# A Perceiver layer on one core: reordering VectorE's denominators, statistics and variances within a step, with one semaphore for sigma and 1/sigma

## The chip, the cores and the metric

The kernel runs on one core of one Trainium2 chip. TensorE (PE) multiplies into PSUM, VectorE (DVE) and ScalarE (ACT) read PSUM and SBUF, GpSimd (POOL) reads and writes SBUF, and SyncE (SP) issues transfers. The metric is device time in microseconds. Three runs of the kernel before took 1099.19, 1103.33 and 1101.31 us, median 1101.31. A comparison of two kernels here can tell about 0.5% from no change.

## The reference, cut to what matters

Nearly all of the time is the first layer, a cross-attention of 128 latents to 12544 context rows with 16 heads of 64. In the reference:

```python
ctx = layernorm(context, ln_c_w, ln_c_b)
kv = ctx @ Wkv
k, v = jnp.split(kv, 2, axis=-1)
attn = jnp.einsum('bhnd,bhsd->bhns', q, k) * scale
attn = jnp.clip(attn, -11.0, 11.0)
attn = jax.nn.softmax(attn, axis=-1)
out = jnp.einsum('bhns,bhsd->bhnd', attn, v)
```

A self-attention over the 128 rows with LoRA weights and a linear layer with fp8 weights follow; they take the last 50 us and are not touched.

## The kernel before, in words

**Tiling.** The 12544 context rows are 98 tiles of 128, handled as 49 pairs. There are two passes over them, each for eight heads, so 98 pair bodies (`pair(p, i, phase)`, the running pair is `gp`), each with two steps, b = 0 and b = 1; the running step is `g`. Every engine has its own `pair` function and runs it for the same pairs; in each pass pair 0 and the pairs from 41 on are written out, and pairs 1 to 40 are a hardware loop of four pairs a turn. Nothing schedules the work: each engine's order is the order of the code, and semaphores (`wait_ge`, `then_inc`) tie the engines together.

**One step on PE.** For step g + 1 the value product (6 matmuls, each operand split in a high and a low part, lines 456 to 458), the two halves of the scores (6 matmuls each, same lines), then for step g the weighted sum `weighted_sum` (8 matmuls, L495). The weighted sum of step g waits for `s_plo` (probabilities, low part) and `s_vlo` (values, low part). This text calls it W.

**One step on ACT.** `p_high` (L802, the high part of the probabilities, after the clip), `v_high` (L788), two `exps` (L795), and in b = 0 `d_high` (L857), the high part of the key differences for pair gp + 2. `d_high` waits for `s_row`, the arrival of that pair's sigma row.

**One step on DVE.** In b = 0 `difference` (L958) for pair gp + 3, in b = 1 `d_low` (L948) for pair gp + 2, which waits for `d_high`; then `p_low` (L968), `v_low` (L953), `add_den` (L977, the softmax denominators) and `clip` (L964) for step g + 1. In the first pass b = 0 also has the statistics of the two tiles of pair gp + 3: `ctx_stats` (L937) twice, `ctx_aggr` (L940) twice and `ctx_veps` (L944).

**The sigma path, first pass only.** `ctx_veps` gives variance + eps of pair gp + 3. On it POOL computes (`ctx_rstd`) sigma into `sig_all` (L405), 1/sigma into `c_rstd` (L406) and 1/sigma into `rstd_all` (L407). SP then copies sigma of the pair into one row of the `diff` tile by two transfers of 128 numbers (`sigma_row`, L313), which `d_high` of that pair waits for, one pair body later. SP's queue holds per pair: `load_rows` and `load_columns` for pair gp + 4, then `sigma_row` for pair gp + 3. In the second pass POOL only copies 1/sigma back (L411), and SP waits for neither.

**Extra work.** The written-out pairs 41 to 44 of the first pass build the second pass's matrices (extra PE products, ACT copies and the DVE lines 1084 and 990). Pair 41 of the second pass inverts the first pass's denominators (`inverse`, L1104, and `normalised`, L1110, on DVE; `denominators_0`, L635, on PE).

Of the kernel before, what the change touches and what calls it, by code (L numbers as in the profile page):

```python
# [23 lines left out]
def perceiver_layer(  # L24
# [22 lines left out]
    SLOTS = 4  # L47
# [7 lines left out]
    with ExitStack() as stack:  # L55
# [3 lines left out]
        def sem(name):  # L59
            return stack.enter_context(nc.semaphore(name))  # L60
# [122 lines left out]
        s_cst = sem("ctx_stats_ready")  # L183
        s_cag = sem("ctx_mean_var_ready")
        s_cvar = sem("ctx_variances_ready")
        s_sig = sem("ctx_sigma_stored")
        s_crstd = sem("ctx_rstd_stored")
        s_diff = sem("ctxT_differences_ready")
        s_row = [sem(f"sigma_row{s}_loaded") for s in range(2)]
        s_sigp = sem("first_sigma_row_computed")  # L190
# [96 lines left out]
        def stored(p, i, ahead):  # L287

            if isinstance(i, int) and i + ahead >= PAIRS:
                p, i = p + 1, i - PAIRS  # L290
            return 2 * (i + ahead + 1) if p == 0 else 2 * PAIRS + i + ahead + 1

        def landed(p, i, phase, ahead, n):

            s = slot(p, phase, ahead, n)
            return (i + (p * PAIRS + ahead - s)) * (16 // n) + 16


        @block.sync
        def _(sp):  # L300
            def load_rows(gp_slot, i):
                pick = bass.ds(i, 1)
                sp.dma_start(x_pair[gp_slot][:, :, :], ctx[pick, :, :, :].rearrange("i s b d -> (i s) b d"))\
                  .then_inc(s_xin[gp_slot], 16)

            def load_columns(gp_slot, i):
                pick = bass.ds(i, 1)
                sp.dma_start(t_pair[gp_slot], ctxT[pick, :, :, :].rearrange("i s k q -> (i s) k q"))\
                  .then_inc(s_tin[gp_slot], 16)

            def sigma_row(gp_slot, i):
                for b in range(2):
                    sp.dma_start(diff[gp_slot][0:1, 0, b * P:(b + 1) * P], sig_all[:, bass.ds(2 * i + b, 1)],  # L313
                                 allow_slow_non_contiguous=True).then_inc(s_row[gp_slot], 16)

            sp.dma_start(x_sb[:, :], x_rows).then_inc(s_x, 16)
            sp.dma_start(x_pair[0][:, :, :], ctx[0, :, :, :]).then_inc(s_xin[0], 16)
            sp.dma_start(t_pair[0], ctxT[0, :, :, :]).then_inc(s_tin[0], 16)
            sp.dma_start(wq[:, 0, :, :], Wq[:, 0, :, :]).then_inc(s_wq[0], 16)
            load_rows(1, 1)  # L320
            load_columns(1, 1)
            sp.dma_start(wkv[:, 1, 0, :, :], Wv[:, 0, :, :]).then_inc(s_wv[0], 16)
            sp.dma_start(wq[:, 1, :, :], Wq[:, 1, :, :]).then_inc(s_wq[1], 16)
            for n in range(2, SLOTS):
                load_rows(n, n)
                load_columns(n, n)
            for n in range(1, 3):
                sp.wait_ge(s_sig, n + 1)
                sp.wait_ge(s_diff, n + 1)
                sigma_row(n % 2, n)  # L330
            sp.dma_start(wkv[:, 0, 1, :, :], Wk[:, 1, :, :]).then_inc(s_wk[1], 16)
            sp.dma_start(wkv[:, 1, 1, :, :], Wv[:, 1, :, :]).then_inc(s_wv[1], 16)

            def late(dst, src):
                sp.dma_start(dst, src, allow_slow_non_contiguous=True).then_inc(s_late, 16)

            scale_all = bass.AP(f_scale.tensor, 0, [[0, P], [1, 1]])
            bias_all = bass.AP(f_bias.tensor, 0, [[0, P], [1, D]])
            late_loads = [(bo_row[:, :], row(bo))]
            for n, (w, a, b_) in enumerate(((aWq, aAq, aBq), (aWk, aAk, aBk), (aWv, aAv, aBv), (aWo, aAo, aBo))):  # L340
                late_loads += [(aw[n][:, :, :], rows(w)), (aa[n], a), (abT[n][:, :], b_.rearrange("d r -> r d"))]
            late_loads += [(abv_row[:, :], row(abv)), (abo_row[:, :], row(abo)),
                           (f_bytes[:, :, :], rows(f_weight.bitcast(U8))), (f_ws[:, :], scale_all), (f_b[:, :], bias_all)]
            assert 16 * len(late_loads) == LATE

            def pair(p, i, phase):
                gp = p * PAIRS + i
                static = isinstance(i, int)
                ended = static and p == PASSES - 1
                if not (ended and i + 4 >= PAIRS):  # L350
                    over = static and i + 4 >= PAIRS
                    ni = i + 4 - PAIRS if over else i + 4
                    if p == 0 and not over:
                        sp.wait_ge(s_cst, 2 * gp + 2)
                        load_rows(slot(p, phase, 4, SLOTS), ni)
                    sp.wait_ge(s_diff, gp + 1)
                    load_columns(slot(p, phase, 4, SLOTS), ni)
                if not (ended and i + 3 >= PAIRS):
                    over = static and i + 3 >= PAIRS
                    ni = i + 3 - PAIRS if over else i + 3  # L360
                    if p == 0 and not over:
                        sp.wait_ge(s_sig, gp + 4)
                    sp.wait_ge(s_diff, gp + 4)
                    sigma_row(slot(p, phase, 3, 2), ni)
                if static and p == 0 and i > LOOPED:
                    at = (i - LOOPED - 1) * 3
                    for dst, src in late_loads[at:at + 3]:
                        late(dst, src)
                if static and p == 1 and i == 0:
                    sp.wait_ge(s_wkEp, 2 * PASSES)  # L370
                    sp.wait_ge(s_wvp, KD * PASSES)
                    for half in range(2):
                        sp.dma_start(wo2[half * DH:(half + 1) * DH, :, :], Wo).then_inc(s_wo, 16)

            assert (PAIRS - LOOPED - 1) * 3 >= len(late_loads)
            passes(sp, pair)


            sp.wait_ge(s_out, 16)
# [3 lines left out]
        def _(pool):  # L383
# [18 lines left out]
            def ctx_rstd(gp, s, s4, i):  # L402
                pool.wait_ge(s_cvar, gp + 1)
                pair_cols = bass.ds(2 * i, 2)
                pool.tensor_tensor(sig_all[:, pair_cols], c_veps[s][:, :], half_pow[:, :], ALU.pow).then_inc(s_sig, 1)  # L405
                pool.tensor_tensor(c_rstd[s4][:, :], c_veps[s][:, :], neg_half[:, :], ALU.pow).then_inc(s_crstd, 1)  # L406
                pool.tensor_tensor(rstd_all[:, pair_cols], c_veps[s][:, :], neg_half[:, :], ALU.pow).then_inc(s_crstd, 1)  # L407

# [44 lines left out]
        def _(pe):  # L453
# [91 lines left out]
            pe.wait_ge(s_latT, KD)  # L545
            for c in range(CH):
                q_heads(0, CHUNK_M[c], Q_BANK[c])
            pe.wait_ge(s_sig, 1)
            for b in range(2):
                ins = pe.matmul(LAT_BANK[0:1, b * P:(b + 1) * P], sig_all[:, b:b + 1], ident[:, :], start=True, stop=True)  # L550
            ins.then_inc(s_sigp, 1)
# [202 lines left out]
        def _(act):  # L754
# [36 lines left out]
            def exps(g, s4, b, c, used=True):  # L791
                act.wait_ge(s_scores, CH * g + c + 1)
                if used and c == 0:
                    act.wait_ge(s_den, g - 1)
                act.activation(ex[b][:, c * HC:(c + 1) * HC, :], sc_bank[c][:, :].rearrange("p (h q) -> p h q", h=HC),  # L795
                               ACT.Exp, scale=c_rstd[s4][:, b:b + 1]).then_inc(s_exp, 1)

# [118 lines left out]
        def _(dve):  # L916
# [18 lines left out]
            def ctx_stats(gp, i, s, b):  # L935
                dve.wait_ge(s_xin[s], i)
                dve.bn_stats(c_stats[b][:, :], x_pair[s][:, b, :]).then_inc(s_cst, 1)  # L937
# [104 lines left out]
            def pair(p, i, phase):  # L1042
# [6 lines left out]
                for b in range(2):  # L1049
# [8 lines left out]
                        difference(s3_4, s3)  # L1058
                    if b == 1 and not (ended and i + 2 >= PAIRS):
                        d_low(gp + 2, slot(p, phase, 2, 2))  # L1060
                    if b == 0 and new_stats:
                        ctx_stats(gp + 3, landed(p, i, phase, 3, SLOTS), s3_4, 0)
                    p_low(g, b)
                    if b == 1 and more1:
                        dve.wait_ge(s_crstd, stored(p, i, 1))
                    if more1:
                        v_low(g + 1, s4, 1 - b)
                    add_den(p, g, b, first=static and i == 0 and b == 0)
                    if b == 0 and new_stats:
                        ctx_stats(gp + 3, landed(p, i, phase, 3, SLOTS), s3_4, 1)  # L1070
                    if b == 0 and new_stats:
                        dve.wait_ge(s_cst, 2 * gp + 8)
                        dve.wait_ge(s_crstd, stored(p, i, 1))
                    if more1:
                        clip(g + 1, 1 - b)
                    if b == 0 and new_stats:
                        ctx_aggr(s3, 0)
                        ctx_aggr(s3, 1)
                        ctx_veps(gp + 3, s3)
                    extra = step_of(p, i, b)  # L1080
                    if p == 0 and extra in QK_STEPS:
                        n = extra - QK_STEPS[0]
# [153 lines left out]
```

## Time and profile before

| | |
|---|---|
| median of three runs | 1101.31 us |
| the profiled execution's own time | 1099.19 us |
| its span | 1097.5 us, mean granted TensorE clock 0.984 |
| PE busy | 1073.6 us (98%) |
| DVE busy | 936.8 us (85%) |
| ACT busy | 660.3 us (60%) |
| POOL busy | 173.9 us (16%) |
| the chain that ended last | PE 94%, DVE 2%, issue 2% |

The span runs from the first to the last instruction. An engine's busy time is the union of its instructions. Matmuls overlap in their records, so that a busy PE is not PE at its peak; what tells is whether W starts at even distances. In the timeline's rows the columns are the start in us, the time in us, the engine, the line, the operation, what it writes and reads, and how many like it follow one another; in brackets the engine's idle time before it and what ended that.

### The profile page before, as it was taken

The page shows a single profiled execution, that of the slowest core. Times are in us where ns is not written, and L with a number is a line of the kernel's source. Part 1 is how long each engine was busy: PE and PEld are TensorE (multiplying, and loading weights), DVE is VectorE, ACT ScalarE, POOL GpSimd, SP SyncE. Part 2 cuts the span into 40 slices and gives each one's busy share as a digit, 9 for nine tenths or more (in the row PEclk, how much of TensorE's full clock was granted, in tenths as well). Part 3 has the DMA queues.
Part 4 walks back from the last instruction along what each step waited for, and adds up shares of the span by engine and source line. Part 5 has one row for each costly group of instructions (what it writes and reads, how often), then busy time and mean ns, then how long its engine had stood idle before and what let it go on. Part 6 is the DMA issues. An engine that isn't in the chain of part 4 may idle for free.

```text
span 1097.5 us, 18091 instructions
## 1 busy us (share of the span) xinstructions
PE 1073.6 (98%) x5452; PEld 905.5 (83%) x5452; DVE 936.8 (85%) x1307; ACT 660.3 (60%) x929; POOL 173.9 (16%) x214
## 2 busy tenths in 40 slices
PE   8999999999999999999999999999999999989977
PEld 6888888888888888888888888888888888868754
DVE  4999999999999999888888888888888888887763
ACT  4666666666666666656666666666666666645611
POOL 3233223323322322211000000000000000000000
PEclk9999999999999999999999999999999999989986
DMA  4322122122122212243321111111111111110000
GB/s 178 111 73 60 60 72 72 48 72 72 50 69 72 65 55 72 59 70 75 80 70 43 32 40 43 43 29 43 43 29 43 43 43 29 43 30 1 1 1 6
DMA packets 60527, 58.65 MB, mean 53 GB/s; under 512 B 39347, under 2 KB 40790, under 8 KB 60374
## 3 DMA queue, kind: packets, MB, share of 16 engines
q1 hardware_dynamic: 60070, 57.67, 18.9%
q10 hardware_dynamic: 432, 0.66, 0.2%
q8 instruction: 14, 0.23, 0.1%
q14 instruction: 11, 0.09, 0.0%
HBM read 58.07 MB, written 0.13 MB: 53 GB/s over the span
## 4 chain that ended last, share of the span: by engine, by line
PE 94%; DVE 2%; issue 2%; ACT 0%; POOL 0%; POOLq 0%; DVEq 0%; ACTq 0%
PE wide L456 24%; PE wide L457 24%; PE wide L458 24%; PE wide L495 17%; DVE rden L1104 1%; PE wide L642 1%; PE wide L503 1%; PE wide L510 1%; PE wide L525 0%; PE wide L531 0%; PE wide L518 0%; DVE ph L968 0%; PE wide L635 0%; POOL den_all L447 0%; PE wide L657 0%
## 5 line engine op out<-in xcount | busy, mean ns | idle before, releaser
L795 ACT ACTIVATE ex<-wide,c_rstd 128x512 f32<-128x512 f32 x392 | 270.2, 689 | 200.4 <-PE wide L458 199.6
L968 DVE TENSOR_TENSOR ph<-ex,ph 128x1024 fp32r<-128x1024 f32 x196 | 240.2, 1225 | 78.4 <-ACT ph L802 78.4
L456 PE MATMUL wide<-qk_hi,d_hi 128*128 128x512 f32 x784 | 305.8, 390 | 0.0
L458 PE MATMUL wide<-qk_hi,d_lo 128*128 128x512 f32 x784 | 305.4, 390 | 0.0
L457 PE MATMUL wide<-qk_lo,d_hi 128*128 128x512 f32 x784 | 305.4, 390 | 0.0
L802 ACT CAST ph<-ex 128x1024 fp32r<-128x1024 f32 x196 | 206.3, 1053 | 156.1 <-DVE ex L964 156.1
L977 DVE TENSOR_TENSOR den_all<-den_all,ex 128x1024 f32<-128x1024 f32 x194 | 235.8, 1216 | 0.0
L495 PEld LDWEIGHTS wide<-ph,vhl 128*128 128x128 f32 x1568 | 213.4, 191 | 24.0 <-DVE ph L968 9.8
L495 PE MATMUL wide<-ph,vhl 128*128 128x256 f32 x1568 | 220.3, 284 | 6.5 <-DVE ph L968 6.5
L456 PEld LDWEIGHTS wide<-qk_hi,d_hi 128*128 128x128 f32 x784 | 147.4, 188 | 31.7 <-DVE qk_lo L982 0.3
L457 PEld LDWEIGHTS wide<-qk_lo,d_hi 128*128 128x128 f32 x784 | 147.4, 188 | 30.5
L458 PEld LDWEIGHTS wide<-qk_hi,d_lo 128*128 128x128 f32 x784 | 147.3, 188 | 30.6
L964 DVE TENSOR_SCALAR ex<-ex 128x1024 f32<-128x1024 f32 x196 | 135.9, 693 | 32.4 <-ACT ex L795 25.2
L456 PE MATMUL wide<-wv_hi,d_hi 128*128 128x512 f32 x392 | 159.4, 407 | 1.7 <-DVE vhl L953 1.7
L457 PE MATMUL wide<-wv_lo,d_hi 128*128 128x512 f32 x392 | 155.4, 396 | 0.0
L458 PE MATMUL wide<-wv_hi,d_lo 128*128 128x512 f32 x392 | 153.3, 391 | 0.0
L953 DVE SCALAR_TENSOR_TENSOR vhl<-wide,c_rstd,vhl 128x512 fp32r<-128x512 f32 x196 | 146.1, 745 | 4.6 <-ACT vhl L788 4.6
L788 ACT ACTIVATE vhl<-wide,c_rstd 128x512 fp32r<-128x512 f32 x196 | 133.7, 682 | 9.2 <-PE wide L458 8.9
L405 POOL TENSOR_TENSOR sig_all<-c_veps,half_pow 128x2 f32 (+1 forms) x49 | 46.2, 944 | 357.9 <-DVE c_veps L944 357.9
L411 POOL COPY c_rstd<-rstd_all 128x2 f32 (+1 forms) x49 | 27.0, 551 | 466.2 <-ACT ex L795 449.6
L458 PEld LDWEIGHTS wide<-wv_hi,d_lo 128*128 128x128 f32 x392 | 74.2, 189 | 16.9
L456 PEld LDWEIGHTS wide<-wv_hi,d_hi 128*128 128x128 f32 x392 | 74.8, 191 | 13.3 <-issue 3.4
(158 smaller groups left out, 646.2 us busy)
## 6 DMA issues: line engine op xcount, KB each, us to landing
t_all<-in_ctxT_dram SPq DMA_DIRECT2D x98, 384.0 KB, 3.1
x_pair<-in_ctx_dram SPq DMA_DIRECT2D x49, 256.0 KB, 2.7
diff<-sig_all SPq DMA_DIRECT2D x194, 0.5 KB, 1.9
wkv<-in_Wo_dram SPq DMA_DIRECT2D x2, 1024.0 KB, 9.9
wq<-in_Wq_dram SPq DMA_DIRECT2D x2, 512.0 KB, 7.6
wkv<-in_Wv_dram SPq DMA_DIRECT2D x2, 512.0 KB, 6.4
wkv<-in_Wk_dram ACTq DMA_DIRECT2D x1, 512.0 KB, 5.2
wkv<-in_Wk_dram SPq DMA_DIRECT2D x1, 512.0 KB, 3.5
```

Source lines behind the costliest of these rows:

```text
L405: pool.tensor_tensor(sig_all[:, pair_cols], c_veps[s][:, :], half_pow[:, :], ALU.pow).then_inc(s_sig, 1)
L456: pe.matmul(dst, hi, mhi, start=start, stop=False)
L457: pe.matmul(dst, hi, mlo, start=False, stop=False)
L458: return pe.matmul(dst, lo, mhi, start=False, stop=stop)
L495: ins = pe.matmul(acc[m][:, a, :, :], vhl[b][:, 2 * m + a, :, :].rearrange("p n d -> p (n d)"), ph[b][:, at, :, :], start=start and a == 0 ...
L788: act.activation(vhl[b][:, :, 0, :], v_bank[:, :].rearrange("p (h d) -> p h d", h=HP), ACT.Identity, scale=c_rstd[s4][:, b:b + 1]).then_in ...
L795: act.activation(ex[b][:, c * HC:(c + 1) * HC, :], sc_bank[c][:, :].rearrange("p (h q) -> p h q", h=HC), ACT.Exp, scale=c_rstd[s4][:, b:b ...
L802: act.copy(ph[b][:, :, 0, :], ex[b][:, :, :]).then_inc(s_phi, 1)
L953: dve.scalar_tensor_tensor(vhl[b][:, :, 1, :], v_bank[:, :].rearrange("p (h d) -> p h d", h=HP), c_rstd[s4][:, b:b + 1], vhl[b][:, :, 0, : ...
L964: dve.tensor_scalar(ex[b][:, :, :], ex[b][:, :, :], EXP_LO, EXP_HI, ALU.max, ALU.min).then_inc(s_clip, 1)
L968: dve.tensor_tensor(ph[b][:, :, 1, :], ex[b][:, :, :], ph[b][:, :, 0, :].bitcast(F32), ALU.subtract)\
L977: dve.tensor_tensor(den[p], den[p], ex[b][:, :, :], ALU.add).then_inc(s_den, 1)
```

## The change

It does four things.

1. `add_den` moves ahead of `p_low` in each step of both passes.
2. In the first pass both `ctx_stats` move to the place behind `v_low` in b = 0, and `ctx_aggr` (twice) and `ctx_veps` move from the end of b = 0 to b = 1, between `v_low` and `clip`. The variances of a pair so leave DVE later in the pair body.
3. The semaphore `s_sig` is gone. POOL's three operations of a pair all count on `s_crstd`. What waited for sigma alone now waits until all three are done: SP's `sigma_row` (`stored(p, i, 3)`), and at the start the first two sigma rows and PE's wait ahead of the first row.
4. ACT's `exps` wait for `s_plo` in place of `s_den`, since the last reader of the old probabilities is now `p_low`.

```diff
@@ semaphores
-        s_sig = sem("ctx_sigma_stored")
-        s_crstd = sem("ctx_rstd_stored")
+        s_crstd = sem("ctx_sigma_rstd_stored")
@@ stored
-            return 2 * (i + ahead + 1) if p == 0 else 2 * PAIRS + i + ahead + 1
+            return 3 * (i + ahead + 1) if p == 0 else 3 * PAIRS + i + ahead + 1
@@ SP, sigma rows (at the start: s_crstd, stored(0, n, 0))
-                        sp.wait_ge(s_sig, gp + 4)
+                        sp.wait_ge(s_crstd, stored(p, i, 3))
@@ POOL, ctx_rstd
-                pool.tensor_tensor(sig_all[:, pair_cols], c_veps[s][:, :], half_pow[:, :], ALU.pow).then_inc(s_sig, 1)
+                pool.tensor_tensor(sig_all[:, pair_cols], c_veps[s][:, :], half_pow[:, :], ALU.pow).then_inc(s_crstd, 1)
@@ ACT, exps
-                    act.wait_ge(s_den, g - 1)
+                    act.wait_ge(s_plo, g - 1)
@@ DVE, pair
-                    if b == 0 and new_stats:
-                        ctx_stats(gp + 3, landed(p, i, phase, 3, SLOTS), s3_4, 0)
+                    add_den(p, g, b, first=static and i == 0 and b == 0)
                     p_low(g, b)
                     if b == 1 and more1:
                         dve.wait_ge(s_crstd, stored(p, i, 1))
+                    if b == 1 and new_stats:
+                        dve.wait_ge(s_cst, 2 * gp + 8)
                     if more1:
                         v_low(g + 1, s4, 1 - b)
-                    add_den(p, g, b, first=static and i == 0 and b == 0)
                     if b == 0 and new_stats:
+                        ctx_stats(gp + 3, landed(p, i, phase, 3, SLOTS), s3_4, 0)
                         ctx_stats(gp + 3, landed(p, i, phase, 3, SLOTS), s3_4, 1)
-                    if b == 0 and new_stats:
-                        dve.wait_ge(s_cst, 2 * gp + 8)
-                        dve.wait_ge(s_crstd, stored(p, i, 1))
-                    if more1:
-                        clip(g + 1, 1 - b)
-                    if b == 0 and new_stats:
+                    if b == 1 and new_stats:
                         ctx_aggr(s3, 0)
                         ctx_aggr(s3, 1)
                         ctx_veps(gp + 3, s3)
+                    if more1:
+                        clip(g + 1, 1 - b)
```

VectorE's order in one pair body of the hardware loop, before, from `difference` of b = 0 to `clip` of b = 1 (`ex` are the probabilities, `ph` their two parts, `vhl` the values' two parts, `den_all` the denominators):

```order
L958 TENSOR_TENSOR diff<-t_all 128x512 [waits d_lo_ready,ctxT_pair2_loaded]
L937 BN_STATS c_stats<-x_pair 128x6 [waits ctx_pair2_loaded]
L968 TENSOR_TENSOR ph<-ex,ph 128x8x128 [waits probs_hi_ready]
L953 SCALAR_TENSOR_TENSOR vhl<-wide,c_rstd,vhl 128x8x64 [waits values_hi_ready]
L977 TENSOR_TENSOR den_all<-den_all,ex 128x1024 [waits denominators_added,probs_clipped]
L937 BN_STATS c_stats<-x_pair 128x6 [waits ctx_pair2_loaded]
L964 TENSOR_SCALAR ex<-ex 128x1024 [waits exp_ready]
L940 BN_AGGR c_mv<-c_stats 128x2 x2
L944 TENSOR_SCALAR c_veps<-c_mv 128x2 [waits ctx_mean_var_ready]
L948 TENSOR_TENSOR d_lo<-diff,d_hi 128x512 [waits d_hi_ready]
L968 TENSOR_TENSOR ph<-ex,ph 128x8x128 [waits probs_hi_ready]
```

The same place after the change (line numbers are one less, since a line is gone), to `clip` of b = 1:

```order
L957 TENSOR_TENSOR diff<-t_all 128x512 [waits d_lo_ready,ctxT_pair2_loaded]
L976 TENSOR_TENSOR den_all<-den_all,ex 128x1024 [waits denominators_added,probs_clipped]
L967 TENSOR_TENSOR ph<-ex,ph 128x8x128 [waits probs_hi_ready]
L952 SCALAR_TENSOR_TENSOR vhl<-wide,c_rstd,vhl 128x8x64 [waits values_hi_ready]
L936 BN_STATS c_stats<-x_pair 128x6 [waits ctx_pair2_loaded] x2
L963 TENSOR_SCALAR ex<-ex 128x1024 [waits exp_ready]
L947 TENSOR_TENSOR d_lo<-diff,d_hi 128x512 [waits d_hi_ready]
L976 TENSOR_TENSOR den_all<-den_all,ex 128x1024 [waits denominators_added,probs_clipped]
L967 TENSOR_TENSOR ph<-ex,ph 128x8x128 [waits probs_hi_ready]
L952 SCALAR_TENSOR_TENSOR vhl<-wide,c_rstd,vhl 128x8x64 [waits values_hi_ready]
L939 BN_AGGR c_mv<-c_stats 128x2 x2
L943 TENSOR_SCALAR c_veps<-c_mv 128x2 [waits ctx_mean_var_ready]
```

The denominators (L977, now L976) stand ahead of `p_low` (L968, now L967) in both steps, and the variances (L944, now L943), which stood ahead of `d_low`, `p_low`, `v_low` and `add_den` of b = 1, stand behind all four, with only `clip` left behind them.

SyncE's wait ahead of the two sigma transfers in the loop, before:

```order
L313 ISA [waits ctxT_differences_ready,ctx_sigma_stored]
L313 DMA diff<-sig_all 1x128x1
L313 ISA
L313 DMA diff<-sig_all 1x128x1
L354 ISA
```

And after:

```order
L361 REGISTER_ALU
L312 ISA [waits ctxT_differences_ready,ctx_sigma_rstd_stored]
L312 DMA diff<-sig_all 1x128x1
L312 ISA
L312 DMA diff<-sig_all 1x128x1
```

The transfers are the same; the semaphore that they wait for is now the one that POOL's last operation of the pair completes, and a register operation has been added ahead of the wait.

## Rows read from the trace of the kernel before

**Rows 1.** Busy time by window, 60 to 440 us: PE, PEld, DVE, ACT, POOL, clock.

```profile
60.00:440.00 380.00, 380.00 (x1953) 324.36 (x1952) 357.19 (x564) 240.88 (x338) 111.50 (x112) 1.00 0.21 64
```

**Rows 2.** Waits in 60 to 440 us: who for whom, us in total, times, longest.

```profile
PEld wide L495 <- DVE ph L968: 2.2, 12, 0.2
```

**Rows 3.** Timeline of the second pass, two steps: W, a clip, a POOL copy.

```profile
519.58 1.12 PE L495 MATMUL wide<-ph,vhl 128*128 128x256 f32 x8
524.64 1.11 PE L495 MATMUL wide<-ph,vhl 128*128 128x256 f32 x8
...
520.51 0.70 DVE L964 TENSOR_SCALAR ex<-ex 128x1024 f32<-128x1024 f32 x1 [0.23 <-ACT ex L795]
...
520.53 0.71 POOL L411 COPY c_rstd<-rstd_all 128x2 f32<-128x2 f32 x1 [9.94 <-ACT ex L795]
```

**Rows 4.** DVE's timeline in a loop pair of the first pass.

```profile
408.19 0.69 DVE L964 TENSOR_SCALAR ex<-ex 128x1024 f32<-128x1024 f32 x1 [0.23 <-DVE c_stats L937]
408.80 0.24 DVE L940 BATCH_NORM_AGGREGATE c_mv<-c_stats 128x2 f32<-128x6 f32 x2
409.07 0.17 DVE L944 TENSOR_SCALAR c_veps<-c_mv 128x2 f32<-128x2 f32 x1
409.15 0.68 DVE L948 TENSOR_TENSOR d_lo<-diff,d_hi 128x512 fp32r<-128x512 f32 x1
410.00 1.23 DVE L968 TENSOR_TENSOR ph<-ex,ph 128x1024 fp32r<-128x1024 f32 x1 [0.16 <-ACT ph L802]
411.14 0.74 DVE L953 SCALAR_TENSOR_TENSOR vhl<-wide,c_rstd,vhl 128x512 fp32r<-128x512 f32 x1
411.80 1.21 DVE L977 TENSOR_TENSOR den_all<-den_all,ex 128x1024 f32<-128x1024 f32 x1
412.93 0.68 DVE L964 TENSOR_SCALAR ex<-ex 128x1024 f32<-128x1024 f32 x1
```

**Rows 5.** POOL's timeline in the same pair.

```profile
409.43 0.95 POOL L405 TENSOR_TENSOR sig_all<-c_veps,half_pow 128x2 f32 x1 [7.22 <-DVE c_veps L944]
410.35 1.42 POOL L406 TENSOR_TENSOR c_rstd<-c_veps,neg_half 128x2 f32<-128x2 f32 x1
411.74 0.69 POOL L407 TENSOR_TENSOR rstd_all<-c_veps,neg_half 128x2 f32 x1
```

**Rows 6.** SP's timeline there, and the transfers' list (last number: us to landing).

```profile
410.52 1.15 SPq L313 DMA_DIRECT2D diff<-sig_all  x2
...
diff<-sig_all SPq DMA_DIRECT2D x194, 0.5 KB, 1.9
```

**Rows 7.** ACT's timeline one pair later, the last exp and `d_high`.

```profile
416.64 0.69 ACT L795 ACTIVATE ex<-wide,c_rstd 128x512 f32<-128x512 f32 x1 [0.67 <-PE wide L458]
417.22 0.61 ACT L857 CAST d_hi<-diff 128x512 fp32r<-128x512 f32 x1
```

**Rows 8.** POOL and DVE side by side in pairs 41 and 42.

```profile
451.30 0.68 POOL L407 TENSOR_TENSOR rstd_all<-c_veps,neg_half 128x2 f32<-128x2 f32 x1
...
451.30 1.26 DVE L968 TENSOR_TENSOR ph<-ex,ph 128x1024 fp32r<-128x1024 f32 x1 [1.17 <-ACT ph L802]
...
464.02 1.08 POOL L407 TENSOR_TENSOR rstd_all<-c_veps,neg_half 128x2 f32<-128x2 f32 x1
...
463.87 0.68 DVE L948 TENSOR_TENSOR d_lo<-diff,d_hi 128x512 fp32r<-128x512 f32 x1
```

**Rows 9.** The second pass's pair 41: DVE and PE round the reciprocals.

```profile
960.76 0.68 DVE L948 TENSOR_TENSOR d_lo<-diff,d_hi 128x512 fp32r<-128x512 f32 x1
961.36 1.22 DVE L968 TENSOR_TENSOR ph<-ex,ph 128x1024 fp32r<-128x1024 f32 x1
...
962.63 1.97 PE L495 MATMUL wide<-ph,vhl 128*128 128x256 f32 x8 [1.81 <-DVE ph L968]
```

**Rows 10.** The first pass's pair 44: DVE's fold of the values, and W.

```profile
496.05 0.69 DVE L990 TENSOR_TENSOR wv_lo<-wide,wv_hi 128x512 fp32r<-128x512 f32 x1 [1.87 <-ACT wv_hi L778]
...
499.34 0.88 PE L495 MATMUL wide<-ph,vhl 128*128 128x256 f32 x6
```

More of the change, by code:

```diff
@@ L327, in _ @@
             for n in range(1, 3):
-                sp.wait_ge(s_sig, n + 1)
+                sp.wait_ge(s_crstd, stored(0, n, 0))
                 sp.wait_ge(s_diff, n + 1)
@@ L547, in _ @@
                 q_heads(0, CHUNK_M[c], Q_BANK[c])
-            pe.wait_ge(s_sig, 1)
+            pe.wait_ge(s_crstd, 1)
             for b in range(2):
```

## The prediction

> **What bounds the kernel now.** I began with the page's busy shares and its chain of waits: PE 98% busy and 94% of the chain, DVE second with 85%. The windows then say where DVE is close: between 60 and 440 us, the loop of the first pass, PE is busy throughout and DVE 357.19 of 380 us, 94% [rows 1]. The waits of that stretch give the price of DVE today: W waits for `p_low` 2.2 us in all, 12 times, at most 0.2 us [rows 2]. In the timeline two W start 5.06 us apart [rows 3], and nearly every step of both passes does, so a pair body takes 10.12 us and is PE's own work. What a reordering on DVE can win there is those 2 us or less; everything else that it can do is a loss. So I look for a new chain longer than 10.12 us a pair.
>
> **The steps between DVE instructions.** From start to start [rows 4]: clip to the next 0.61, aggregates to `ctx_veps` 0.27, `p_low` to `v_low` 1.14, `v_low` to the next 0.66, `add_den` to the next 1.13, `ctx_veps` to the next 0.08. `d_low` to the next is 0.60 [rows 9], and I take `difference` (same shape) as the same. A clip that waits for its exp starts 0.93 after W (520.51 less 519.58) [rows 3]; call that its natural place. `d_high` stands 0.11 ahead of the end of the last exp (417.22 against 417.33) [rows 7], so 0.14 ahead of the natural clip, which starts 0.03 behind that end.
>
> **DVE alone still fits.** The step without statistics is clip, `d_low`, `add_den`, `p_low`, `v_low`, aggregates: `ctx_veps` starts 0.61 + 0.60 + 1.13 + 1.14 + 0.66 + 0.27 = 4.41 behind clip, which leaves 0.65 us to the next clip. The work of a pair does not change; DVE is busy for 357.19 / 380 x 10.12 = 9.51 us of it [rows 1], and this step takes 4.41 + 0.08 = 4.49 of them, so the other, with both statistics, takes 5.02, just under 5.06. `p_low` now starts 0.61 + 0.60 + 1.13 = 2.34 behind clip and ends at 3.56; W comes 5.06 - 0.93 = 4.13 behind clip. So W has 0.57 us to spare, and in the plain steps of the second pass `add_den` costs nothing: it fills the time in which DVE waited for `p_high`. The wait of `exps` on `s_plo` is also free, since that `p_low` is a step old.
>
> **The sigma path becomes a loop of one pair.** `ctx_veps` of a pair in b = 1 leads over POOL, SP, the transfers and `d_high` to `d_low` in b = 1 of the next pair, behind which the next `ctx_veps` now stands in DVE's order. Before, `ctx_veps` stood ahead of that `d_low`. The length of this loop, from one `ctx_veps` start to the next:
> - to POOL's start 0.36 (409.43 less 409.07) [rows 4, 5];
> - POOL's three operations. Now SP waits for all three; before for the first, so 410.38 to 412.43 = 2.05 us are added by the semaphore alone [rows 5]. How long they take depends on DVE: L405 ends 0.55 us behind the end of `d_low`, L406 0.54 behind the end of `p_low` [rows 4, 5], and the copy 520.53 ends 0.03 behind the end of the clip [rows 3]. POOL, I conclude, stands still while such a DVE operation runs, and needs 0.55 more behind it; unhindered it takes 0.68 (451.30) [rows 8]. 464.02 shows that it gets its turn between two DVE operations that follow each other at once: it ended 0.55 behind `d_low` [rows 8]. Each POOL operation starts 0.03 ahead of its predecessor's end [rows 5];
> - POOL's end to SP's issue 0.14 (410.38 to 410.52), the second issue 0.65 later (1.15 for both, 0.50 for one, estimated from the pair), landing 1.9 later [rows 6]: 2.69 together with the 0.14;
> - landing to `d_high` 0.15: no row shows ACT waiting for it; I take SP's 0.14 as the near row, with 0.03 and 0.4 as ends;
> - `d_high` 0.61 [rows 7], 0.04 to `d_low`, then `d_low`, `add_den`, `p_low`, `v_low`, aggregates: 0.60 + 1.13 + 1.14 + 0.66 + 0.27 = 3.80.
>
> From POOL's end on this is 2.69 + 0.15 + 0.61 + 0.04 + 3.80 = 7.29 us. POOL's end, counted from the start of `ctx_veps`, now decides.
>
> *DVE on time.* Clip starts 0.65 behind `ctx_veps`. L405 runs 0.36 to 1.05; L406 starts at 1.02, stands behind clip (to 1.34), ends 1.89; L407 starts 1.86 just as `add_den` starts (0.65 + 0.61 + 0.60 = 1.86). If it slips in ahead it ends at 2.54, and the loop is 9.83: sigma is there 0.19 us before `d_high` wants it (5.38 against 0.65 + 5.06 - 0.14 = 5.57), nothing waits. If `add_den` (to 3.07) goes first it ends at 3.62; the loop is 10.91, `d_low` and the next `ctx_veps` come 0.79 late, and W has only 0.57 to spare.
>
> *DVE late.* Clip then follows `ctx_veps` at once (0.08 to 0.77). L405 ends 1.32, L406 starts 1.29, again as `add_den` starts (1.29). If it slips in: ends 1.98, L407 starts 1.95, waits for `add_den` (to 2.51), ends 3.06; loop 10.35. If not: L406 ends 3.06, L407 waits for `p_low` (to 3.65), ends 4.20; loop 11.49. Both are over 10.12, so once late DVE stays late, and PE waits 0.23 or 1.37 us a pair, until the written-out pairs from 41 on, where PE has extra products of its own.
>
> So one lost tie in 40 pairs is enough. The nearest row for the tie is 451.30: POOL's and DVE's start the same 0.01 us, POOL took its plain 0.68, DVE 1.26 in place of 1.23 [rows 8]. So POOL mostly slips in, but its lead is a few ns and I don't trust it forty times. I take: late early on, then slipping in, 40 x 0.23 = 9.2 us, with 0 and 40 x 1.37 = 55 as ends.
>
> The Trainium skill (SBUF — State Buffer, Who interferes with whom) says that VectorE and GpSimd share a port pair, which "Whoever issues first gets" for the whole instruction; the waits of POOL above agree with it. By that rule a tie in which `add_den` is issued first is lost, and the loop would be the 11.49 one.
>
> **The other places.** The fold steps of pairs 42 to 44: behind L990 come now `difference`, `add_den`, `p_low`: 0.61 + 0.60 + 1.13 + 1.22 = 3.56, so it ends 499.61 against W at 499.34 [rows 10]: 0.33 us late with the 0.06 that W takes, twice; for L1084 by the same count 0.14, four times: 1.2 us together. The reciprocals of pair 41: `p_low` stood 0.60 behind `d_low` (961.36), and W had to wait for it [rows 9]; with `add_den` between it comes 1.13 later, twice, since the second reciprocal waits for a PE product behind that W: 2.3 us (0 to 4, as the granted clock fell near those gaps and may do so longer). Start of the second pass: 0.3. The regained waits of today: -0.2. Together 3.6 us. PE's wait for three POOL operations at the start, and the first sigma rows, are hidden by loads and products that end later; the loads of SP now stand behind a later sigma row, but have over 3 us of slack.
>
> **Sum.** 9.2 + 3.6 = 12.8 us. On the profiled execution's 1099.19 that is 1112.0; the median of the runs is 2.12 us higher, and on it I get 1114.1, so 1114.
>
> **The rivals.**
> - *Not slower: the loop stays open.* L407 slips in ahead of `add_den` in each of 40 pairs, and the sigma row keeps its 0.19 us. Then only the 3.6 us stay: 1104.9, within 0.5%. For it: row 451.30. Against: the margin; a landing 0.2 us late, or ACT needing 0.35, decides as well.
> - *The tie is lost throughout.* PE waits 1.37 us in each pair: 1101.3 + 3.6 + 55 = 1160. For it: `add_den` starts as early as POOL or earlier. Against: row 451.30. Mixtures fill the space between.
> - *DVE gains:* if PE's 2.2 us of waits and more come back and the reciprocals cost nothing, 1099.
>
> A measurement here tells 0.5% (5.5 us) from nothing. Chances: loop closed with most ties won (1107 to 1130) 0.38; mostly lost (1130 to 1160) 0.20; loop open 0.34; gains 0.04, something worse 0.04. Slower: 0.38 + 0.20 + 0.04 = 0.62; of the open case 0.33 is within 0.5%; faster 0.05. The likeliest case alone is 1107 to 1130; the range reaches to both others, 1101 to 1160.
>
> **What the changed profile would show.** In the first pass's loop: W's distance 10.35 a pair or more, ACT's `d_high` waiting for the transfer of `sig_all`, DVE's `d_low` waiting for `d_high`, clip directly behind `ctx_veps`, POOL's L406 at either 0.69 or 1.77 us. If instead W keeps 10.12 and `d_high` waits for nothing, the loop is open and my forecast is wrong by its 9.2 us. SP's issue of the sigma row must stand 0.14 behind L407. In the second pass the steps keep 5.06; at the reciprocals `p_low` comes 1.1 later twice. If PE's granted clock falls in the first pass, the loss is larger than all of these.

## The result, and the profile after

The changed kernel takes 1156.35 us in the median of four runs (1154.04 to 1159.28), the kernel before 1100.25. The ratio is 1.0513, 95% interval 1.0469 to 1.0559: 5% slower. I had forecast slower, but 1114; the time is 56 us above the kernel before where I had put 13, and it stands where the second rival put it (the tie lost throughout, 1160). The profiled execution has a span of 1154.8 us against 1097.5.

The page after, busy times and the two lines of the chain of waits:

```profile
PE 1085.6 (94%) x5452; PEld 902.9 (78%) x5452; DVE 925.6 (80%) x1307; ACT 658.4 (57%) x929; POOL 208.5 (18%) x214
...
PE 54%; DVE 12%; issue 10%; POOL 10%; DMA 6%; ACT 3%; SPq 2%; POOLq 1%; DVEq 0%; ACTq 0%
PE wide L455 14%; PE wide L456 13%; PE wide L457 13%; PE wide L494 10%; DMA diff<-sig_all 6%; POOL c_rstd L405 6%; DVE ph L967 5%; POOL rstd_all L406 4%; DVE vhl L952 2%; ACT d_hi L856 2%; SPq L312 2%; DVE den_all L976 2%; DVE rden L1101 1%; PE wide L641 1%; PE wide L502 1%
```

PE was 94% of the chain. Now it is 54%, and beside it stand, in the order of the loop that the prediction names, POOL's L405 and L406, the transfer of `sig_all`, ACT's `d_high` (L856) and DVE's `p_low` (L967). No engine has more work. POOL's busy time went from 173.9 to 208.5 us all the same, since its operations stand still longer. POOL's lines by group, 60 to 480 us (columns: count, busy us, mean ns of one, idle before it):

```profile
L405 POOL TENSOR_TENSOR c_rstd<-c_veps,neg_half 128x2 f32<-128x2 f32 x37 | 65.5, 1771 | 0.0
L406 POOL TENSOR_TENSOR rstd_all<-c_veps,neg_half 128x2 f32 x37 | 43.3, 1169 | 0.0
```

The same two operations took 1.42 and 0.69 us before [rows 5]. The mean of 1771 ns is one value and not a mixture: the single ones lie between 1768 and 1773 ns, so that the tie was lost in every pair. Who waited for whom in the first pass's loop of the changed kernel (us in total, times, longest):

```profile
ACT d_hi L856 <- DMA diff<-sig_all: 67.1, 38, 1.8
DVE d_lo L947 <- ACT d_hi L856: 62.7, 37, 1.7
PEld wide L494 <- DVE ph L967: 56.7, 37, 1.6
PE wide L494 <- DVE ph L967: 41.1, 37, 1.1
```

The last two answer to [rows 2], where it was 2.2 us. The waits of `d_high`, of `d_low` and of W are one wait handed on, once a pair. One turn of the loop in the timeline:

```profile
68.89 0.17 DVE L943 TENSOR_SCALAR c_veps<-c_mv 128x2 f32<-128x2 f32 x1
69.00 0.69 DVE L963 TENSOR_SCALAR ex<-ex 128x1024 f32<-128x1024 f32 x1
69.61 0.69 DVE L957 TENSOR_TENSOR diff<-t_all 128x512 f32<-128x512 f32 x1
70.21 1.22 DVE L976 TENSOR_TENSOR den_all<-den_all,ex 128x1024 f32<-128x1024 f32 x1
71.35 1.22 DVE L967 TENSOR_TENSOR ph<-ex,ph 128x1024 fp32r<-128x1024 f32 x1
...
76.55 0.69 DVE L947 TENSOR_TENSOR d_lo<-diff,d_hi 128x512 fp32r<-128x512 f32 x1 [1.67 <-ACT d_hi L856]
...
80.36 0.17 DVE L943 TENSOR_SCALAR c_veps<-c_mv 128x2 f32<-128x2 f32 x1
...
69.25 1.00 POOL L404 TENSOR_TENSOR sig_all<-c_veps,half_pow 128x2 f32 x1 [7.62 <-DVE c_veps L943]
70.21 1.77 POOL L405 TENSOR_TENSOR c_rstd<-c_veps,neg_half 128x2 f32<-128x2 f32 x1
71.95 1.17 POOL L406 TENSOR_TENSOR rstd_all<-c_veps,neg_half 128x2 f32 x1
...
73.24 1.15 SPq L312 DMA_DIRECT2D diff<-sig_all  x2
...
75.89 0.62 ACT L856 CAST d_hi<-diff 128x512 fp32r<-128x512 f32 x1 [1.74 <-DMA diff<-sig_all]
...
68.10 1.22 PE L494 MATMUL wide<-ph,vhl 128*128 128x256 f32 x8 [1.12 <-DVE ph L967]
73.26 1.12 PE L494 MATMUL wide<-ph,vhl 128*128 128x256 f32 x8
79.56 1.21 PE L494 MATMUL wide<-ph,vhl 128*128 128x256 f32 x8 [1.08 <-DVE ph L967]
```

`ctx_veps` to `ctx_veps` is 11.47 us and W to W 11.46 (before 10.12). Follow it: L404 stands behind the clip (ends 69.69) and ends at 70.25. L405 starts at 70.21, in the same 0.01 us as `add_den`, and ends 0.55 behind `add_den`'s end (71.43). L406 ends 0.55 behind `p_low`'s end (72.57). SP issues 0.12 later, `d_high` starts 2.65 after that issue, then `d_low`, `add_den`, `p_low`, `v_low`, aggregates, `ctx_veps`. It began two turns earlier, with DVE still on time: there the third operation met `add_den` at 48.34, took 1.77 us, and the next `ctx_veps` came 10.92 us behind the one before it.

Where the 57.3 us of span went, by the starts of W in both traces:

| stretch | before | after | more |
|---|---|---|---|
| start to the first W | 31.58 | 31.03 | -0.55 |
| first pass, pairs 0 to 40 | 415.22 | 467.52 | 52.3 |
| pairs 41 to 45, fold steps | 62.67 | 64.43 | 1.76 |
| pairs 46 to 48, to the second pass | 30.36 | 31.13 | 0.77 |
| second pass, pairs 49 to 89 | 414.92 | 415.03 | 0.1 |
| second pass, 90 and 91, reciprocals | 29.29 | 31.16 | 1.87 |
| pairs 92 to the last W | 58.91 | 58.97 | 0.1 |
| behind the last W | 54.5 | 55.6 | 1.1 |

The rows of the reciprocals and of the end also differ between executions in which the change plays no part. In e2 and e7 below, whose order at the reciprocals is the one before, that stretch took 26.8 and 27.2 us and not 29.3; behind the last W the profiles of all kernels lie between 53.9 and 60.2 us. In both places the granted clock is at its lower level for a shorter or longer time: in the kernel before for two stretches of 3.4 us at the reciprocals, in e2 and e7 for one.

### The profile page after: what moved, and what is told of

The parts are those of the page before. It is cut to its first block, busy times and chain, and to the rows that moved or that the text cites. A ratio compares the mean times of both kernels' runs of the same rounds, so it can differ in the third digit from the quotient of the medians.

```text
span 1154.8 us, 18155 instructions
## 1 busy us (share of the span) xinstructions
PE 1085.6 (94%) x5452; PEld 902.9 (78%) x5452; DVE 925.6 (80%) x1307; ACT 658.4 (57%) x929; POOL 208.5 (18%) x214
## 4 chain that ended last, share of the span: by engine, by line
PE 54%; DVE 12%; issue 10%; POOL 10%; DMA 6%; ACT 3%; SPq 2%; POOLq 1%; DVEq 0%; ACTq 0%
PE wide L455 14%; PE wide L456 13%; PE wide L457 13%; PE wide L494 10%; DMA diff<-sig_all 6%; POOL c_rstd L405 6%; DVE ph L967 5%; POOL rstd_all L406 4%; DVE vhl L952 2%; ACT d_hi L856 2%; SPq L312 2%; DVE den_all L976 2%; DVE rden L1101 1%; PE wide L641 1%; PE wide L502 1%
## 5 line engine op out<-in xcount | busy, mean ns | idle before, releaser
L794 ACT ACTIVATE ex<-wide,c_rstd 128x512 f32<-128x512 f32 x392 | 266.2, 689 | 200.2 <-PE wide L457 200.1
L494 PE MATMUL wide<-ph,vhl 128*128 128x256 f32 x1568 | 225.6, 287 | 51.7 <-DVE ph L967 51.4
L967 DVE TENSOR_TENSOR ph<-ex,ph 128x1024 fp32r<-128x1024 f32 x196 | 239.0, 1219 | 1.2 <-ACT ph L801 1.2
L976 DVE TENSOR_TENSOR den_all<-den_all,ex 128x1024 f32<-128x1024 f32 x194 | 236.5, 1219 | 0.2
L947 DVE TENSOR_TENSOR d_lo<-diff,d_hi 128x512 fp32r<-128x512 f32 x98 | 67.4, 688 | 68.9 <-ACT d_hi L856 67.2
L404 POOL TENSOR_TENSOR sig_all<-c_veps,half_pow 128x2 f32 (+1 forms) x49 | 48.4, 988 | 379.9 <-DVE c_veps L943 379.9
L856 ACT CAST d_hi<-diff 128x512 fp32r<-128x512 f32 x96 | 59.2, 617 | 70.2 <-DMA diff<-sig_all 70.2
```

Of the source, the lines that this page charges most:

```text
L494: ins = pe.matmul(acc[m][:, a, :, :], vhl[b][:, 2 * m + a, :, :].rearrange("p n d -> p (n d)"), ph[b][:, at, :, :], start=start and a == 0 ...
L856: act.copy(d_hi[s2][:, :, :], diff[s2][:, :, :]).then_inc(s_dhi, 1)
L967: dve.tensor_tensor(ph[b][:, :, 1, :], ex[b][:, :, :], ph[b][:, :, 0, :].bitcast(F32), ALU.subtract)\
L976: dve.tensor_tensor(den[p], den[p], ex[b][:, :, :], ALU.add).then_inc(s_den, 1)
```

## Which part of the change closes the loop

The theory after the result is the prediction's own loop, with the tie lost each time. Rival A: the new order on DVE itself (add_den ahead of p_low) delays W. Rival B: the merged semaphore alone does. The first experiments undo one part or do one part alone. Their ratios are to the kernel before as it ran beside them, 1098.5 to 1101.2 us in the median.

**e1: the changed kernel, but SyncE waits for sigma alone.**

```diff
-                        sp.wait_ge(s_crstd, stored(p, i, 3))
+                        sp.wait_ge(s_crstd, stored(p, i, 3) - 2)
```

> The changed kernel, with SyncE's wait ahead of the sigma row in the loop lowered by 2 counts, so that it waits for POOL's first operation of the pair alone. Theory (the sigma loop: ctx_veps, three POOL operations that stand behind DVE's two-input operations, transfer, d_high, d_low, back to ctx_veps): POOL's part falls from 4.2 to at most 1.4 us behind ctx_veps, the loop from 11.5 to 8.7 us, under PE's 10.12, so d_high waits for nothing and W's distance is 10.12 a pair again; what stays are the 4 to 5 us outside the loop: 1104 to 1106 us. Rival A (the order on DVE itself, add_den ahead of p_low, delays W): stays above 1150. Rival B (the merged semaphore alone): also 1104, told apart by e2.

Measured: 1102.52 us, ratio 1.0042 (1.0019 to 1.0064). One count in one wait gives back 54 of 56 us, with DVE's order as changed. Rival A falls. The waits of its loop hold no line for `d_high`, `d_low` or W any more:

```profile
POOL sig_all L404 <- DVE c_veps L943: 253.4, 37, 6.9
ACT ex L794 <- PE wide L457: 93.9, 151, 0.7
ACT ph L801 <- DVE ex L963: 40.5, 75, 0.8
DVE ex L963 <- ACT ex L794: 24.1, 75, 0.5
```

POOL's third operation loses its tie against `add_den` here too, in each of 40 pairs, and ends 3.62 us behind `ctx_veps`; nobody waits for it. One of them:

```profile
210.33 1.77 POOL L406 TENSOR_TENSOR rstd_all<-c_veps,neg_half 128x2 f32 x1
...
210.34 1.22 DVE L976 TENSOR_TENSOR den_all<-den_all,ex 128x1024 f32<-128x1024 f32 x1
```

**e2: the kernel before, with the merged semaphore alone** (`s_sig` gone, three counts a pair, SyncE waits for `stored(p, i, 3)`).

> The kernel before, with the semaphore merged (SyncE waits for all three POOL operations) and DVE's order untouched. Theory: the sigma row is issued 2.05 us later, but ctx_veps is at the end of b = 0, so it lands at about 415.1 in the clock of the trace before, against d_high at 417.2: 2 us to spare, no change, 1100 to 1101 us. Rival B (the later issue by itself is what costs): 1150 or so.

Measured: 1099.85 us, ratio 1.0018 (1.0000 to 1.0036). Rival B falls. A small thing that I had not expected is in its waits, 60 to 440 us:

```profile
DVE ex L963 <- DVE c_stats L936: 8.4, 37, 0.2
PEld wide L494 <- DVE ph L967: 8.1, 33, 0.3
```

In the kernel before the clip waited behind the statistic 9 times, 2.0 us together, here 37 times, and W waits 8.1 us in place of 2.2 [rows 2]; pairs 0 to 40 take 417.89 us, 2.7 more. The order on DVE is the same; I did not try what in the counting by threes does it.

**e3: the kernel before, with add_den alone ahead of p_low.**

```diff
+                    add_den(p, g, b, first=static and i == 0 and b == 0)
                     p_low(g, b)
...
                         v_low(g + 1, s4, 1 - b)
-                    add_den(p, g, b, first=static and i == 0 and b == 0)
...
-                    act.wait_ge(s_den, g - 1)
+                    act.wait_ge(s_plo, g - 1)
```

> The kernel before, with only add_den moved ahead of p_low (and exps waiting for s_plo). Statistics, variances and the semaphores as before. Theory: nothing closes in the loop; only the fold steps, the start of the second pass and the reciprocals cost: +3 to +5 us, 1104 to 1105 us. In the loop the statistic and difference now stand with add_den ahead of p_low in b = 0 (0.61 + 0.60 + 0.34 + 1.13 = 2.68, p_low ends 3.90 behind clip, W at 4.13: just in time), so W may wait up to 0.1 us there. Rival A (the order on DVE is what costs in the loop): 1140 to 1156 us.

Measured: 1103.98 us, ratio 1.0054 (1.0034 to 1.0074). Its loop shows no wait of W at all. The places outside the loop cost as the theory has them, a little more: 5 to 6 us.

**e9: the changed kernel, SyncE waits for two of the three POOL operations** (`stored(p, i, 3) - 1`).

> The changed kernel with SyncE's wait lowered by 1 count, for POOL's first two operations of the pair instead of all three. Theory: with DVE on time the second operation ends 1.9 us behind ctx_veps, 9.2 us round the loop, which stays open: 1101 to 1106 us. The lost tie of the third operation is still there, and nobody waits for it. Rival (anything later than the first operation closes the loop): 10.35 us a pair or more, 1115 us.

Measured: 1104.65 us, ratio 1.0052 (1.0029 to 1.0075). The loop is open. So it takes late variances and the wait for the third operation together.

**e7: late variances and merged semaphore, add_den back behind v_low.**

```diff
-                    add_den(p, g, b, first=static and i == 0 and b == 0)
                     p_low(g, b)
...
                         v_low(g + 1, s4, 1 - b)
+                    add_den(p, g, b, first=static and i == 0 and b == 0)
```

> The changed kernel with add_den back behind v_low (statistics and variances late, semaphore merged). Theory (loop of sigma with POOL behind DVE): behind ctx_veps DVE now has clip, difference, a wait for p_high, p_low. The second POOL operation finds difference just ended and runs free; the third starts as p_low does. If it slips in, the loop is about 9.9 us and open: 1100 to 1103 us; if it loses, 11.0 us: 1135 us. By the row at 451.30, where DVE had stood idle before p_low, it slips in. Rival (late variances with the merged wait suffice, wherever add_den stands): 1150 to 1156 us.

Measured: 1118.49 us, ratio 1.0178 (1.0147 to 1.0209), which none of the expectations gave. The timeline of DVE in its loop:

```profile
303.79 0.17 DVE L943 TENSOR_SCALAR c_veps<-c_mv 128x2 f32<-128x2 f32 x1
303.90 0.69 DVE L963 TENSOR_SCALAR ex<-ex 128x1024 f32<-128x1024 f32 x1
304.50 0.68 DVE L957 TENSOR_TENSOR diff<-t_all 128x512 f32<-128x512 f32 x1
305.78 1.24 DVE L967 TENSOR_TENSOR ph<-ex,ph 128x1024 fp32r<-128x1024 f32 x1 [0.59 <-ACT ph L801]
...
309.40 0.67 DVE L963 TENSOR_SCALAR ex<-ex 128x1024 f32<-128x1024 f32 x1
310.00 0.68 DVE L947 TENSOR_TENSOR d_lo<-diff,d_hi 128x512 fp32r<-128x512 f32 x1
311.19 1.23 DVE L967 TENSOR_TENSOR ph<-ex,ph 128x1024 fp32r<-128x1024 f32 x1 [0.52 <-ACT ph L801]
```

DVE is never idle but for two waits of 0.59 and 0.52 us on `p_high`; with the 9.51 us of work that the prediction counted, that is 10.62 a pair, and W's distances are 5.22 and 5.40, 10.62 together. So here DVE itself bounds, together with the `p_high` that it waits for. `d_high` does wait for its transfer here (1.33 us at 309.25), but it ends at 309.88, ahead of `d_low` at 310.00, and no `d_low` waits for it. The moved `add_den` fills just this hole; that half of the change does what it can do, and e7 is the price of late statistics without it. I had followed only the sigma loop and not DVE's own.

## Whether it is the tie, and how narrow it is

**e4: the changed kernel with one instruction more**, a memset of one column between `difference` and `add_den`.

```diff
+                    if b == 0 and new_stats:
+                        dve.memset(gap[:, :], 0.0)
                     add_den(p, g, b, first=static and i == 0 and b == 0)
```

> The changed kernel with one more DVE instruction: a memset of one column (a write, no input) between difference and add_den in b = 0 of the first pass. Theory (POOL's L405 or L406 loses a tie of a few ns against add_den and then waits 1.1 us for it, and the next waits for p_low): the memset delays add_den by 0.05 to 0.1 us, POOL slips in, its part falls from 4.2 to 3.1 us behind ctx_veps and the loop from 11.50 to about 10.4: the kernel gets faster by an added instruction, to 1115 to 1120 us, or to 1105 if the loop opens. If POOL's waits behind DVE have nothing to do with it: 1156 us or more.

Measured: 1107.29 us, ratio 1.0068 (1.0045 to 1.0091). Forty-nine microseconds are gained by added work; the loop opened. DVE and POOL in its timeline:

```profile
310.46 0.69 DVE L964 TENSOR_SCALAR ex<-ex 128x1024 f32<-128x1024 f32 x1 [0.47 <-ACT ex L795]
311.07 0.68 DVE L958 TENSOR_TENSOR diff<-t_all 128x512 f32<-128x512 f32 x1
311.68 1.25 DVE L977 TENSOR_TENSOR den_all<-den_all,ex 128x1024 f32<-128x1024 f32 x1
311.70 0.06 DVE L1062 MEMSET gap<- 128x1 f32 x1
...
311.67 0.69 POOL L407 TENSOR_TENSOR rstd_all<-c_veps,neg_half 128x2 f32 x1
```

POOL's third operation takes 0.69 us and `add_den` 1.25 in place of 1.22: POOL went first and DVE paid 0.03. The clip has 0.47 us of idle time ahead of it again, since DVE is no longer late. The memset stands ahead of `add_den` in the order, though its record starts 0.02 behind; it delays `add_den` by some 0.01 us and not by the 0.05 to 0.1 expected, and that was enough.

**e5: the memset ahead of difference**, so that `difference` and `add_den` follow each other directly.

```diff
+                        if new_stats:
+                            dve.memset(gap[:, :], 0.0)
                         difference(s3_4, s3)
```

> The changed kernel with the one-column memset ahead of difference (behind clip) in place of behind it, so that difference and add_den still follow each other directly. Theory, by time (POOL loses because it asks at the moment at which add_den takes over from difference; 0.05 us decide): difference and add_den both come 0.06 us later relative to clip, behind which POOL's operation ends, so POOL asks 0.06 us earlier in DVE's order, slips in and the loop opens as in e4: 1104 to 1110 us. Rival, by neighbour (a POOL operation that comes while two two-input operations of DVE follow each other gets no turn; e4 won only because a memset stood between them): as the changed kernel, 1150 to 1160 us.

Measured: 1121.92 us, ratio 1.0205 (1.0174 to 1.0236): neither. Its trace shows the middle case, which the prediction had taken for the changed kernel. In pair 0 POOL loses, and the loop closes:

```profile
38.71 1.22 DVE L977 TENSOR_TENSOR den_all<-den_all,ex 128x1024 f32<-128x1024 f32 x1
...
38.70 1.77 POOL L407 TENSOR_TENSOR rstd_all<-c_veps,neg_half 128x2 f32<-128x2 f32 x1
```

Two pairs later, in the closed loop, POOL slips in with its second operation:

```profile
58.13 0.69 DVE L964 TENSOR_SCALAR ex<-ex 128x1024 f32<-128x1024 f32 x1
58.75 0.69 DVE L958 TENSOR_TENSOR diff<-t_all 128x512 f32<-128x512 f32 x1
...
59.35 1.25 DVE L977 TENSOR_TENSOR den_all<-den_all,ex 128x1024 f32<-128x1024 f32 x1
...
58.38 0.99 POOL L405 TENSOR_TENSOR sig_all<-c_veps,half_pow 128x2 f32 x1 [7.65 <-DVE c_veps L944]
59.34 0.69 POOL L406 TENSOR_TENSOR c_rstd<-c_veps,neg_half 128x2 f32<-128x2 f32 x1
59.99 1.17 POOL L407 TENSOR_TENSOR rstd_all<-c_veps,neg_half 128x2 f32 x1
```

A pair then takes 10.40 us (prediction 10.35), and 11.5 in the two pairs (6 and 10) in which it loses again. The profiled execution took 1117.4 us and the median is 1121.9. As one lost tie costs 1.1 us, a typical run would have lost some four more; that is inferred from the times, since only one execution was profiled.

**e8: two memsets ahead of difference.**

> The kernel of e5 (memset ahead of difference) with a second one-column memset beside the first. In e5 POOL started 10 ns ahead of add_den in pair 0 and lost, and with 12 to 18 ns in the pairs behind it mostly won, so that the loop stayed closed at 10.40 us. Theory (whether POOL gets in ahead of add_den is a matter of some ns of lead, and one loss closes the loop for good): the second memset gives POOL some 10 to 60 ns more, pair 0 is won, the loop never closes, W's distance is 10.12: 1104 to 1108 us. If it isn't the lead, but the closed loop holds for another reason: again 1115 to 1122 us.

Measured: 1104.41 us, ratio 1.0045 (1.0024 to 1.0066). The loop never closes.

By how much POOL's operation starts ahead of `add_den`, from the starts in ns that the traces hold, for all pairs of the first pass up to pair 40 in which the two meet:

| kernel | POOL ahead by | POOL first | `add_den` first |
|---|---|---|---|
| changed | 2 to 7 ns | 0 | 40 |
| e1, e9 and e10 (e10 is told of below), the changed order | 1 to 7 ns | 0 | 120 |
| e5, memset ahead of `difference` | 10 to 18 ns | 38 | 3 (at 10, 11, 13 ns) |
| e8, two memsets there | 18 to 24 ns | 41 | 0 |
| e4, memset behind `difference` | 12 to 14 ns, once 7 | 41 | 0 |

In all but e4 `add_den` stands directly behind `difference`, and the outcome goes with the lead: it turns at 10 to 13 ns. e8 and e1 are the closest pair, since in both it is POOL's third operation with DVE on time. In e4 the memset itself stands between, so that its win at 7 ns says nothing on the lead. The trace shows when each operation starts and not when it asks for SBUF; whether the 12 ns are a time between the two, or something else in how turns are given, stays open.

## A version that beats both

The traces of both kernels have a place where a long DVE instruction makes W late: the reciprocals of 3.36 us in the second pass [rows 9].

**e6: the kernel before, each of those two reciprocals cut into four of 128 columns, one a step**, and what follows them moved to later steps (the excerpt leaves those lines out).

```diff
-        DEN_STEPS, WO_STEPS = range(0, 2), range(4, 8)
+        DEN_AT, NORM_AT, LORA_AT, WO_STEPS = (0, 5), (4, 9), 10, range(11, 15)
...
+            def inverse_part(c, n, src):
+                if n == 0:
+                    dve.wait_ge(s_denp, c + 1)
+                cols = slice(n * P, (n + 1) * P)
+                ins = dve.reciprocal(rden[c][:, cols], src[:, cols])
+                if n == 3:
+                    ins.then_inc(s_rden, 1)
```

> The kernel before, with the two reciprocals of 512 columns in the second pass's pair 41 cut into eight of 128 columns, one a step from pair 41 to 45, and what follows them moved behind. Theory of the reciprocals (a DVE instruction of 3.4 us makes p_low and W late by 2 us, twice, and the granted clock halves for two stretches of 3.4 us behind it): each part of 0.9 us fits where DVE waits for p_high and exps, W waits for nothing and the clock stays: from W of pair 90 to W of pair 92 about 23 us in place of 29.3, in all 5 to 7 us less than before, 1092 to 1094 us. Rival: the clock falls for another reason, and only the waits of 4 us come back: 1096; or the parts make every step a bit late and nothing is won: 1100.

Measured: 1093.49 us, ratio 0.9947 (0.9922 to 0.9971). W of pair 90 to W of pair 92 is 21.1 us in place of 29.3, 8 us less in the profile, and 5.7 less than in e2, whose order is the same there; the ratio gives 6. That is just above the 0.5% that a comparison can tell here, and its interval leaves out 1. Windows of 955 to 1013 us, first e6, then the kernel before (PE, PEld, DVE, ACT, POOL busy, granted clock, DMA share, GB/s):

```profile
955.00:1013.00 58.00, 58.00 (x298) 49.06 (x296) 54.83 (x66) 37.06 (x51) 2.84 (x4) 1.00 0.07 18
```

```profile
955.00:1013.00 58.00, 54.42 (x254) 44.49 (x253) 46.64 (x50) 30.17 (x41) 3.17 (x4) 0.94 0.07 19
```

In e6 the granted clock stays at its upper level, 2.4 GHz. Before it was 0.94 in the mean, so some (1 - 0.94) x 2 x 58 = 7 us at half, and the two W that had waited are the ones that took 1.97 and 1.44 us in place of 1.12 (962.63 [rows 9] and 972.22). Each part of the reciprocal takes 0.95 us. So the first theory holds; with the waits gone the clock did not fall there, in the profiles of e6 and of e10, while it fell in those of all ten kernels with the long reciprocals. The rival that it falls for another reason does not hold.

**e10: e6's reciprocals in the kernel of e1.**

> The kernel of e1 (the changed order, SyncE waiting for sigma alone) with the split reciprocals of e6. Theory: the changed order wins nothing in the loop, since PE has no wait to give back there, and costs 1.8 us in the fold steps and 1.3 at the passes' joint, so this comes out 2 to 3 us behind e6: 1095 to 1097 us. The reciprocals no longer cost more with add_den ahead of p_low, if DVE's 5.04 us of work in those steps still fit: then W keeps 5.06. Rival: with add_den ahead, p_low comes after the part of the reciprocal as well (0.61 + 0.9 + 0.6 + 1.13 = 3.24 behind clip, ends 4.46 against W at 4.13), W waits 0.3 to 0.4 us in each of eight steps: 1098 to 1100 us.

Measured: 1096.54 us, ratio 0.9977 (0.9958 to 0.9996), 3 us behind e6. The rival named with it is seen too: in the steps with a part of the reciprocal W's distance is 5.35 at times (between 961.84 and 967.19, for one), where e6 keeps 5.06. The changed order has nothing to give back in this kernel even when its loop is open.

## The prediction, point by point

- **PE bounds, DVE is close, a reordering can win 2 us at most.** Held: all versions with an open loop lie above the kernel before, except where the reciprocals were cut.
- **DVE alone still fits.** Held: e1 and e3 have no wait of W in the loop; the second pass keeps 5.06.
- **The sigma path becomes a loop of one pair.** Held in place and in length. Four lengths were worked out. Open (9.83, under 10.12): in e4 and e8 POOL ends 2.54 us behind `ctx_veps`, as in that sum, and a pair takes 10.12. On time with the tie lost (10.91): 10.92 in the pair in which the changed kernel's loop closed. Late and slipping in (10.35): e5 with 10.40. Late and losing (11.49): the changed kernel with 11.47. Its members: 2.69 + 0.15 from POOL's end to `d_high` were 2.77 (73.12 to 75.89), DVE's five steps 3.80 were 3.81.
- **Which length.** This step failed. The term of the sum for the loop was "late early on, then slipping in", 40 x 0.23 = 9.2 us, because the row nearest was 451.30, where both started together and POOL took its plain 0.68 [rows 8]. The loop cost 52.3 us, 1.3 a pair, since POOL lost all 40 ties. That row was near by its starting times but not by its neighbours: DVE had stood idle for 1.17 us before it, and in the changed kernel `add_den` directly follows another operation with two SBUF inputs. The runs show that behind such a neighbour POOL needs some 12 ns of lead, and it has 2 to 7; at 451.30 it had 3 and went first. That the idle time made the difference rests on this one row and was not tried by itself. My sums gave the same 0.01 us for both starts (1.86 against 1.86, and 1.29 against 1.29), which cannot decide a lead of some ns; I should have taken both ends at even odds.
- **The rule on the shared port pair.** The Trainium skill (SBUF — State Buffer, Who interferes with whom) has the operation that issues first hold the pair. I had set its outcome at 11.49 and given it 0.20, against the row at 451.30. It named the right length. By their starts in the trace POOL's operation was the one ahead, by 2 to 7 ns, and still waited in all 40 pairs; where the two differ the measurement decides, and for a lead of a few ns the starts in the trace do not tell who goes first.
- **The other places, 3.6 us.** Undersized: fold steps 1.76 for 1.2, start of the second pass 0.77 for 0.3. The reciprocals show 1.87 for 2.3 against the profile before and 4.4 against e2's; behind the last W there are 1.1 for nothing, within what that stretch varies by. The kernels with an open loop and `add_den` ahead (e1, e3, e8, e9) come out 0.42 to 0.54% slower, 5 to 6 us, and e4 0.68%.
- **Start-up and loads hidden.** Held: the first W is not later, and no wait on a load shows in the loop. One detail was misread, ahead of the prediction too: PE's wait at the start is `pe.wait_ge(s_crstd, 1)`, one count, so that it still waits for the first sigma alone.
- **What would show it.** `d_high` waits for the transfer, `d_low` for `d_high`, the clip follows `ctx_veps` within 0.11, and L406, now L405, took 1.77, one of the two values named. The granted clock did not fall in the first pass.

## What to carry to other kernels

When an instruction is moved behind others on its engine, follow what it starts until it comes back to that engine: if it comes back ahead of the instruction's new place, a loop over all its latencies has been made, and one that was pipelined over two turns has to fit in one. Merging semaphores lengthens such a loop by everything that the merged one counts; make the consumer wait for the exact count that it needs (one number gave back 54 us here). A sum that ends in a tie is two forecasts: look at what each outcome triggers, and whether one loss can be made good.

## What the runs showed of the hardware

- A GpSimd `pow` on 128x2 in SBUF that started while VectorE ran an operation with two SBUF inputs (or a few ns ahead of it), or during the fp32 clip of 1024 columns in 0.69 us, ended 0.55 us behind it: behind `add_den` it took 1.77 us in place of 0.69.
- Where `add_den` directly followed `difference`, GpSimd's operation lost at every lead of 1 to 7 ns (160 pairs), lost three times at 10 to 13 ns, and went first in the other 79 pairs, at 12 to 24 ns. The VectorE operation that yields is 0.03 us longer (1.25 against 1.22).
- An added memset of one column made the kernel 49 us faster, since it moved this order by some ns. Cutting a reciprocal of 3.36 us into four of 0.95 made each column dearer and the kernel 6 us faster.
